# Attention's score banks: two slots of three in place of three slots of two

## The edit

The eight banks of a key tile are counted chunk by chunk (bank r holds chunk r // 4 of head r % 4) and go through two slots of three banks in units of two, three and three banks, with one exponential for each. The probabilities of a tile are stored in the same order, chunk by chunk. Products of a chunk wait for the units that hold that chunk: two units for the first, three for the second.

```diff
-UNITS = GROUPS * KT * JH
-PROBS = 2 * JH
-SLOT = [u % 3 for u in range(UNITS - 4)] + [0, 1, 0, 2]
+BANKS_OF = ((0, 2), (2, 5), (5, 8))
+PER_TILE = len(BANKS_OF)
+UNITS = GROUPS * KT * PER_TILE
+PROBS = 2
...
-        probs = part([P, PROBS, T])
+        probs = part([P, PROBS, CHUNKS * JH, CHUNK])
...
             def exps(n, first):
                 for s in range(UNITS):
-                    if s % JH == 0 and not (first and s < PROBS):
-                        act.wait_ge(pv_done, GROUPS * KT * n + s // JH - 1)
+                    m, k = divmod(s, PER_TILE)
+                    lo, hi = BANKS_OF[k]
+                    if k == 0 and not (first and m < PROBS):
+                        act.wait_ge(pv_done, GROUPS * KT * n + m - 1)
                     act.wait_ge(scores_done, UNITS * n + s + 1)
-                    act.activation(probs[:, s % PROBS, :], bank(2 * SLOT[s], 2), ACT.Exp,
+                    act.activation(probs[:, m % PROBS, lo:hi, :], bank(3 * (s % 2), hi - lo), ACT.Exp,
                                    scale=SCALE).then_inc(exp_done, 1)
...
             def scores(n, s, first):
...
-                before = [a for a in range(s) if SLOT[a] == SLOT[s]]
-                if before:
-                    pe.wait_ge(exp_done, UNITS * n + before[-1] + 1)
-                elif not first:
-                    last = max(a for a in range(UNITS) if SLOT[a] == SLOT[s])
-                    pe.wait_ge(exp_done, UNITS * n - UNITS + last + 1)
-                for c in range(CHUNKS):
+                if s >= 2 or not first:
+                    pe.wait_ge(exp_done, UNITS * n + s - 1)
+                lo, hi = BANKS_OF[k]
+                for r in range(lo, hi):
+                    c, j = divmod(r, JH)
                     for strip in range(0, P, 32):
-                        ins = pe.matmul(bank(2 * SLOT[s] + c)[strip:strip + 32, :],
+                        ins = pe.matmul(bank(3 * (s % 2) + r - lo)[strip:strip + 32, :],
...
             def products(n, m, c, first):
...
-                    pe.wait_ge(exp_done, UNITS * n + JH * (m + 1))
+                pe.wait_ge(exp_done, UNITS * n + PER_TILE * m + 2 + c)
...
-                                    probs[:, (m * JH + j) % PROBS, c * CHUNK:(c + 1) * CHUNK],
+                                    probs[:, m % PROBS, c * JH + j, :],
...
             def step(n, first):
                 for m in range(GROUPS * KT):
...
-                    scores(n, JH * m, first)
-                    scores(n, JH * m + 1, first)
+                    scores(n, PER_TILE * m, first)
                     if behind:
                         products(*behind, 0, first)
-                    scores(n, JH * m + 2, first)
-                    scores(n, JH * m + 3, first)
+                    scores(n, PER_TILE * m + 1, first)
                     if behind:
                         products(*behind, 1, first)
+                    scores(n, PER_TILE * m + 2, first)
```

More of the change, by code:

```diff
@@ L392, in _ @@
                 for g in range(GROUPS):
-                    sp.wait_ge(scores_done, UNITS * n - UNITS + KT * JH * (g + 1))
+                    sp.wait_ge(scores_done, UNITS * n - UNITS + KT * PER_TILE * (g + 1))
                     row_loads(sp, n, g, rows_loaded[g], True)
@@ L1251, in scores @@
             def scores(n, s, first):
-                g, rem = divmod(s, KT * JH)
-                kt, j = divmod(rem, JH)
-                if rem == 0:
+                m, k = divmod(s, PER_TILE)
+                g, kt = divmod(m, KT)
+                if m % KT == 0 and k == 0:
                     pe.wait_ge(rows_loaded[g], 16 * ROW_DMAS * (n + 1) - 16)
@@ L1274, in products @@
                 g, kt = divmod(m, KT)
-                if c == 0:
-                    if kt == 0:
-                        pe.wait_ge(vst_ready, GROUPS * n + g + 1)
-                    pe.wait_ge(exp_done, UNITS * n + JH * (m + 1))
+                if c == 0 and kt == 0:
+                    pe.wait_ge(vst_ready, GROUPS * n + g + 1)
+                pe.wait_ge(exp_done, UNITS * n + PER_TILE * m + 2 + c)
                 if kt == 0 and not (first and g == 0):
```

## The program it belongs to

```python
# 4 batches, 1024 tokens, 256 channels, 16 heads of 16 channels
xd = (x @ W_down).reshape(b, t, h, s)
keys    = einsum('bthk,hik->bthi', xd, tokeys) * s ** -0.25
queries = einsum('bthk,hik->bthi', xd, toqueries) * s ** -0.25
values  = einsum('bthk,hik->bthi', xd, tovalues)
attn = softmax(einsum('bqhs,bkhs->bhqk', queries, keys), axis=-1)
out  = einsum('bhqk,bkhs->bqhs', attn, values).reshape(b, t, e) @ W_unify + b_unify
...
x = x + layernorm(attention(layernorm(x)))
x = x + layernorm(ffn(layernorm(x)))       # nine routed paths, not touched by the change
```

## Where the time went without the edit

| | before |
|---|---|
| median of 3 runs | 839.87 us (838.36 to 842.03) |
| profiled execution: its time, its span | 838.64 us, 836.9 us |
| first exponential begins, last begins | 112.6 us, 581.2 us |
| TensorE, ScalarE busy in the span | 756.0 us, 616.8 us |
| exponentials (L626), busy | 469.5 us (x512) |
| score matmuls (L1267), busy | 270.3 us (x4096) |
| product matmuls (L1283), busy | 270.0 us (x2048) |

### Its profile

One profiled execution on the slowest core, in us unless ns is written; L12 is line 12 of the kernel. 1 busy time (PEld: TensorE's weight loads), 2 busy tenths in 40 slices (PEclk: granted clock), 3 DMA queues, 4 the chain that ended last, 5 costly groups with the idle time before them and its releaser, 6 DMA issues.

```text
span 836.9 us, 18454 instructions
## 1 busy us (share of the span) xinstructions
PE 756.0 (90%) x7290; PEld 356.2 (43%) x7294; DVE 318.8 (38%) x771; ACT 616.8 (74%) x783; POOL 130.2 (16%) x138
## 2 busy tenths in 40 slices
PE   3999879999999999999999999999968997989870
PEld 1555433333333333333333333333854755657360
DVE  7899830011011001101100110110865678676674
ACT  1554469999999999999999999998044453573411
POOL 5332230000000000000000000000110144433333
PEclk9999989999999999999999999999979999999995
DMA  4476564574366346416623641600000000001011
GB/s 146 164 137 196 178 143 63 58 97 58 61 72 78 44 56 76 59 20 75 76 31 45 76 55 23 76 0 0 1 1 0 1 1 25 26 0 51 0 51 50
DMA packets 43918, 49.62 MB, mean 59 GB/s; under 512 B 9334, under 2 KB 31295, under 8 KB 43879
## 3 DMA queue, kind: packets, MB, share of 16 engines
q1 hardware_dynamic: 42742, 48.81, 34.1%
q10 hardware_dynamic: 1136, 0.31, 0.2%
HBM read 31.93 MB, written 17.17 MB: 59 GB/s over the span
## 4 chain that ended last, share of the span: by engine, by line
PE 64%; DVE 16%; issue 7%; ACT 6%; DMA 2%; SPq 1%; POOL 1%; another core or an unknown queue 1%; POOLq 0%; DVEq 0%; ACTq 0%
PE psum L1283 26%; PE psum L1267 24%; PE psum L1400 5%; ACT region L626 4%; PE psum L1373 2%; DVE region L1002 2%; PE psum L1323 2%; DMA qk_parts<-comb 2%; PE psum L1346 1%; DVE amax L817 1%; DVE comb L816 1%; DVE ln_v_stats L758 1%; PE psum L1192 1%; DVE vall L1037 1%; DVE ln_t_stats L758 1%
## 5 line engine op out<-in xcount | busy, mean ns | idle before, releaser
L626 ACT ACTIVATE region<-psum 128x1024 f32<-128x1024 f32 x512 | 469.5, 1143 | 5.6 <-PE psum L1267 5.6
L1283 PE MATMUL psum<-region 128*32 128x512 f32 x2048 | 270.0, 599 | 3.1 <-ACT region L626 0.8
L1267 PE MATMUL psum<-region 99*32 99x512 bf16 x4096 | 270.3, 382 | 2.3 <-issue 2.3
L1267 PEld LDWEIGHTS psum<-region 99*32 99x32 bf16 x4096 | 116.9, 96 | 214.6 <-issue 149.4
L912 DVE STREAM_TRANSPOSE region<-psum 128x512 f32<-128x512 f32 x32 | 22.9, 717 | 422.9 <-PE psum L1283 422.8
L1283 PEld LDWEIGHTS psum<-region 128*32 128x32 f32 x2048 | 53.7, 109 | 89.1 <-ACT region L626 55.7
L494 POOL COPY region<-vall 128x512 f32 (+1 forms) x16 | 9.7, 613 | 403.2 <-PE psum L1283 403.1
L1400 PE MATMUL psum<-w,vall 128*128 128x256 f32 x320 | 71.0, 380 | 0.0
L1373 PE MATMUL psum<-region,w 128*128 128x512 f32 x128 | 62.6, 612 | 5.0 <-DVE vall L1037 5.0
L1400 PEld LDWEIGHTS psum<-w,vall 128*128 128x128 f32 x320 | 60.6, 190 | 10.6 <-issue 2.4
L706 ACT ACTIVATE region<-region,shift_v,ln_v_rstd 128x256 f32<-128x256 f32 x32 | 16.6, 589 | 55.4 <-DVE shift_v L1086 55.4
(11 more groups left out here) (139 smaller groups left out, 622.7 us busy)
## 6 DMA issues: line engine op xcount, KB each, us to landing
region<-qk_parts SPq DMA_DIRECT2D x192, 128.0 KB
qk_parts<-comb SPq DMA_DIRECT2D x48, 256.0 KB, 3.0
xall<-in_L_attn_x SPq DMA_DIRECT2D x8, 512.0 KB, 3.5
out<-region SPq DMA_DIRECT2D x8, 512.0 KB, 2.9
w<-in_L_ffn_W SPq DMA_DIRECT2D x1, 512.0 KB
w<-in_L_ffn_W SPq DMA_DIRECT2D x2, 256.0 KB
shift_parts<-zeros SPq DMA_DIRECT2D x1, 384.0 KB, 2.3
region<-shift_parts SPq DMA_DIRECT2D x14, 24.0 KB
```

The costliest lines, as they stand in the source:

```text
L626: act.activation(probs[:, s % PROBS, :], bank(2 * SLOT[s], 2), ACT.Exp, scale=SCALE).then_inc(exp_done, 1)
L1267: ins = pe.matmul(bank(2 * SLOT[s] + c)[strip:strip + 32, :], krows[g][0:ROWS, j, kt * P + strip:kt * P + strip + 32], qrows[g][0:ROWS, j, ...
L1283: ins = pe.matmul(bank(6 + c)[j * 32:(j + 1) * 32, :], vst[g][:, kt, j, :], probs[:, (m * JH + j) % PROBS, c * CHUNK:(c + 1) * CHUNK], sta ...
```

## Timing with the edit

Slower: a run takes 3.5% more time than it did.

The changed kernel took 869.87 us (median of four runs; 869.42 to 870.82) against 839.82 us before (also four runs), a ratio of 1.0351 with a 95% interval of 1.0325 to 1.0377. It is slower by 30.05 us. The profiled execution has a span of 867.7 us against 836.9 us, at the same mean granted clock of 0.972.

The account below looks back on a forecast made before the run. The prediction took a two-slot loop between TensorE and ScalarE to bound the kernel: 0.23 + 1.075 + 0.43 + 2.14 = 3.875 us a tile, 26 us more over 128 tiles (19 us in a lower case). It forecast 864 us, 852 to 873.

Parts of the forecast that it names:

- ScalarE sets the pace before, and TensorE has about 0.2 us of slack a tile: Attention, kernel before: ScalarE busy 200.00 of 200 us, about 3.67 us a tile; TensorE waits 0.2 us for an exponential.
- The loop of two slots binds: Attention key tiles: third scores' exponential, next tile's second scores, second chunk's products, third scores again; 3.875 us a tile.
- hand-over: From TensorE's score matmuls to the start of ScalarE's exponential: 0.23 us, read where ScalarE once ran dry.
- 1.075: Time in us from an exponential's start to TensorE's use of its slot, for 1,024 columns.
- The term of 0.43 us for 512 more columns: Wider exponential in the loop: another 512 columns should add about 0.43 us, an estimate from three readings.
- The exponential of 1.07 us that was taken as a lone one: Reading behind the 512-column estimate: a lone exponential of 1,024 columns at 1.07 us.
- the copy of 0.585 us: Reading behind the 512-column estimate: a lone 512-column copy on ScalarE at 0.585 us.
- half of 0.915: Reading behind the 512-column estimate: half the 0.915 us by which one exponential was queued behind another.
- the lower case: If 512 columns add only 0.37 us to the exponential, the kernel is 19 us slower.
- The sum of the loop's terms: 0.23 + 1.075 + 0.43 + 2.14 = 3.875 us a tile, 0.2 us more than before; 26 us over 128 tiles.
- One start of ScalarE saved per tile is then idle time: Attention on ScalarE: the change saves one instruction start per tile, which becomes idle time under the two-slot loop.
- the prediction's case of a faster kernel (827 us): Loop does not bind, ScalarE sets the pace with one start of perhaps 0.1 us fewer per tile; chance of faster 0.05.

## Afterwards

### Why the prediction was right, and where its size was short

The main cause is the loop that two slots close: second scores, products of the second chunk, third scores, their exponential, and back. It took 3.90 us a tile in the changed kernel's trace, against 3.67 us before, and the exponentials' whole stretch grew by 29.7 us of the 30.05 us. Moving the products out of that loop, with nothing else changed, brought the changed kernel from 869.87 to 849.02 us; taking one bank out of it instead (units of three, two and three banks) brought it to 847.77 us. The kernel before with storing chunk by chunk and its three slots kept took 841.96 us, the same as without (ratio 1.0001, 0.9977 to 1.0024). With two slots of two banks and nothing else changed, the kernel before took 880.49 us.

Point by point:

- **ScalarE sets the pace before, and TensorE has about 0.2 us of slack a tile.** Right: 220 exponentials in 200 us without a gap before, and the same 220 when order and storing were changed and the number of slots was not, though the exponentials then stood queued longer (recorded at 1.419 us on average against 1.145). The slack is the difference between the tile's 3.67 us and TensorE's four pieces of 0.86 us.
- **The loop of two slots binds: second scores, products, third scores, hand-over, exponential, back, 3.875 us a tile.** Right, with each term read in the trace after: second scores and products 0.66 + 0.86 us (predicted 0.64 + 0.86), third scores and hand-over 0.87 us (predicted 0.64 + 0.23), the exponential 1.45 us and the way back to TensorE 0.06 us, together 1.51 (predicted 1.075 + 0.43 = 1.505).
- **The term of 0.43 us for 512 more columns.** The size was right, for they add 1.450 - 1.019 = 0.431 us, but the rows named for it do not give it. The exponential of 1.07 us that was taken as a lone one was queued: the trace of before has it begin 0.91 us after the one ahead (116.22 and 117.13), and a lone one takes 1.02 us. With 1.07, the difference to the copy of 0.585 us is 0.485 us, and half of 0.915 is 0.46; both would have given a total of 870 to 873 us. No row gives the 0.37 us of the lower case.
- **The size: 864 us predicted, 869.87 us measured.** The sum of the loop's terms gave 26 us, hence 866 us. The stated time lies 2 us lower, towards the case of 0.37 us, which did not come. The tile grew by 0.23 us (3.67 to 3.90) where the sum had 0.205, about 3 us over 128 tiles; most of that is the 0.02 us by which the second scores took longer than their 0.64. Some 1 us is left outside the loop.
- **One start of ScalarE saved per tile is then idle time.** Right in that it brought nothing, though it shows as exponentials that no longer overlap rather than as gaps: in the trace after, the third exponential began 1.51 us after the second (304.77 and 306.28), where a queued one follows after 1.34 us. The saving is also smaller than the 0.1 us that the prediction's case of a faster kernel (827 us) allowed. From start to start, a queued exponential of 1,536 columns took 1.34 us in the variant with the products moved, and one of 1,024 about 0.915 us before: 0.915 + 2 x 1.34 = 3.60 us a tile against 4 x 0.915 = 3.66 us. Had no loop bound, that would be an estimated 0.06 x 128 = 8 us, not 13 us.

Where that small saving comes from can be read from the durations. In the trace after, 1,024 columns took 1,019 ns and 1,536 columns 1,450 ns, which is 0.842 ns per column and some 157 ns fixed. A queued exponential starts about 104 to 110 ns before the one ahead of it ends (1.019 - 0.915, 1.45 - 1.34). So joining two queued exponentials saves some 50 ns of ScalarE's time, while one that another engine waits for costs its full length. The Trainium skill, page "ScalarE: Activation LUTs", section "What ACT_TABLE_LOAD costs", gives an activation with immediate scale and bias 186 ns plus 0.833 ns per element, and an overlap of about 93 ns between neighbours. The traces come close to it, with a smaller fixed part (157 ns) and a longer overlap (104 to 110 ns), and the sums here go by the traces.

What the predicted loop hid is a second one right under it. Any two neighbouring units of three banks in two slots make a loop of scores, hand-over and both exponentials in a row. It took 3.73 us in the traces of both variants that shortened the first loop, the one with the products moved and the one with units of three, two and three banks. That is above the 3.67 us of before, so neither of the two reached 840 us.

### What to carry to other kernels

Fewer, larger units save an engine its fixed cost per instruction, but they are paid for in slots, and the two must be weighed in one sum: follow a slot from its refill through the consumer, back to the producer and through whatever the producer does in its order before the next refill, and compare that time with the busiest engine's work per tile. Here 0.06 us saved on ScalarE stood against a loop 0.23 us longer than the old pace. When a loop binds, the order of the producer's other work and the size of the unit inside the loop move the time while the work stays the same.

### What the runs showed of the hardware

- An engine can read 98% busy and not be the limit: ScalarE's records filled 195.85 of 200 us after the change, but queued without a wait the same exponentials would have needed about 3.60 of every 3.90 us, an estimate from the spacing of queued ones.
- The recorded length of a queued exponential is not its cost: 1,024 columns were recorded at 1,145 ns on average before and at 1,419 ns with scores made and stored chunk by chunk in three slots, and in both kernels 220 of them began in 200 us.
- In the loop's sum the way from TensorE to ScalarE counts more than the way back: from the end of the third scores' columns (305.41 + 0.64) to the start of their exponential it took 0.23 us, from the end of an exponential to the next scores in its slot 0.06 us. The trace of before gave the same 0.23 us where ScalarE had run dry, at 118.41 us. Most of the 0.23 us is the end of the matmuls themselves as the profile records it: the twelve second scores, from 303.89, are recorded for 0.83 us, 0.19 us more than their columns, and their exponential began 0.05 us after that end, at 304.77.
